# A new order of all pieces on five engines, in a kernel of four graph-attention layers on one core

## The chip, the cores and the metric

The kernel runs on one core of a Trainium2 chip. The metric is device time in microseconds, from the first to the last instruction of one launch. A core has five engines with a queue of instructions each: TensorE (PE; matmuls, with its weight loads as PEld), VectorE (DVE), ScalarE (ACT), GpSimd (POOL) and SyncE (SP), which here only issues transfers (DMA). Every queue runs in the order in which it is written; queues wait for one another by semaphores.

## The reference

Eight graphs of 1024 nodes with 128 features go through four attention layers, each with a residual and a layer norm. Cut to what matters:

```python
def layer01(x, adj, a):        # L0 and L1
    e = leaky_relu(einsum('bid,bjd,kd->bkij', x, x, a), 0.2)
    s = where(adj == k + 1, e[:, k], -9e15)     # k = 0..3
    return softmax(s) @ x
def layer2(x, adj):            # 4 heads
    xp = x @ W.T + b
    s = leaky_relu(a_src[:, :, None, :] + a_dst[:, :, :, None], 0.2)
    return softmax(s + where((adj > 0) | eye, 0, -inf)) @ xp
def layer3(x, adj):            # 8 heads
    e = leaky_relu(e_i[..., None] + e_j[..., None, :], 0.2) * exp(-0.1 * (max(adj) - adj))
    return elu(softmax(where(adj == 0, -inf, e)) @ h)
x = layernorm(x + layer(x, adj))   # after each of the four
```

adj holds zeros and ones, with 1/64 of ones. The kernel tests that on the device (the flag) and has a second, general path behind a branch, which doesn't run with these inputs.

## The kernel before

**Pieces.** The nodes of a graph are eight tiles of 128. The work of a graph is cut into pieces, each a small function on one engine, named for what it does, with the layer, the graph and the tile or head as arguments.

Layers 0 and 1, per tile i: `scores` (PE, lines 1910 and 1915, into the one score bank `sp`), `lift` (ACT, L745), `row_max` (DVE, L1164), `expo` (ACT, L762), `weights_turned` (PE, L1927), `pt_copy` (one half on ACT, L770, one on DVE, L1176), `weighted` (PE, L1946, into `pv`), `finish` (DVE, L1186 to 1192: residual and statistics), `root` (POOL, L549 and 551) and `normal` (POOL, L559: the scaling, into XB or XC). `scores` of tile i + 1 waits for `row_max` of tile i. A layer begins with `rows_turned` (PE, L1885), two halves of four transposed tiles of XA or XB, which for layer 1 wait for each tile's `normal`; then `xt` (ACT, L736) and `scaled` (DVE, L1157) copy them. `edge_tile` (DVE, L1151) turns a tile of the adjacency into `other`, `square` (ACT) tests it, `edges_turned` (PE, L1935) and `edges` (ACT, L777) make the transposed mask during layer 1.

Layers 2 and 3 (L2 with 4 heads, L3 with 8): `heads_turned` (PE, L1958), `projections` (PE, L1965) and `projected` (DVE), `key_top`, `key_top_spread`, `key_max`, `key_signs`, `shifts` (small ones), `query_rows` (PE, L1973, and ACT, L794, into QR), `products` on DVE (L1313), `cast` (ACT, L811), `residue` (DVE, L1321) and `last_part` (DVE, L1329), which split the values in three bf16 parts, first for k = 1, then for k = 0. `mask_products` (PE, L2000, three groups, each emptied by `mask_sums`, DVE, L1336) needs the parts of k = 1 and the mask. Then per head: `steps` (ACT, L825, five tiles in two parts) and `own_steps` (DVE, L1358, three tiles), `cut` (DVE, L1374, three parts), `products` on PE (L2026 for L2, L2021 for L3, two halves), `take` (DVE, L1348 or 1345, one per half) and `combine` (POOL, L592 to 596). PE's half q of head h + 1 waits for the `take` of half q of head h. `outputs`, `statistics`, `root_half` and `normal_half` end a layer; for L3 `normal_half` is POOL's (L578, into y_out).

**Transfers, on SP:** `load_x`, `load_edges` (L395, a ring of four tiles), `copy_mask` (L401), `restore_blocks` (L407, the mask's diagonal blocks, needed by L3's `mask_products`), `load_query` (L420, one head's rows into a ring of four) and `store` (L438).

**Order.** Each engine has a function `together(ahead, middle, behind)`, the order written out by hand for one round, in which three graphs are at work: the one ahead in layer 0, the middle one in layers 0, 1 and 2, the one behind in 2 and 3. The rounds are called as

```python
together((0, 0), None, None)
together((1, 1), (0, 0), None)
together((2, 2), (1, 1), (0, 0))
with pe.Fori(1, B - 2) as g:
    together((g + 2, g + 2), (g + 1, g + 1), (g, g))
together(None, (7, 7), (6, 6))
together(None, None, (7, 7))
```

So five rounds run in a hardware loop, with four branches back, and the rest is unrolled. Before, a body ends inside L2's heads: on PE with products(L2, 2, 0), on DVE with take(L2, 2, 0), on ACT with pt_copy(0, 4).

## Time and profile before

| | us |
|---|---|
| median of 3 runs | 1640.38 (1639.88 to 1641.62) |
| the profiled execution, its own time | 1640.37 |
| its span, first to last instruction | 1638.4 |
| PE busy | 1410.8 (86%) |
| DVE busy | 1263.6 (77%) |
| ACT busy | 1125.9 (69%) |
| POOL busy | 611.7 (37%) |
| mean granted clock of TensorE | 0.946 |

The span is the program's first to its last instruction; an engine's busy time leaves out waits, branches and semaphore instructions. TensorE's clock has two levels, 2.4 GHz (1.00 in the rows) and 1.2 GHz (0.50). The profile tells for each idle stretch which event ended it ("<- POOL XB L559"); "issue" means that nothing it shows was waited for.

### The profile page before, as it was taken

To read this page: it belongs to the slowest core of one execution; us is meant where nothing else is said; L and a number is where in the kernel's file an instruction comes from. 1 tells how busy PE (TensorE), PEld (TensorE's weight loads), DVE (VectorE), ACT (ScalarE), POOL (GpSimd) and SP (SyncE) were. 2 spreads that over 40 slices of the span, in tenths; PEclk is the share of its full clock that TensorE was granted. 3 is DMA by queue.
4 is the path that set the end of the run, shared out by engine and by line. 5 is a ranking of instruction groups with operands and counts; after the bars stand their busy time and mean duration, and the time that the engine had idled before them with its cause. 6 is when DMAs were issued, how large, how long until landed. Compare 5 with 4: busy or idle time off the path is not lost. (4 is left out here: it accounts for less than half of the span.)

```text
span 1638.4 us, 46338 instructions
## 1 busy us (share of the span) xinstructions
PE 1410.8 (86%) x18300; PEld 1183.0 (72%) x18300; DVE 1263.6 (77%) x2669; ACT 1125.9 (69%) x1409; POOL 611.7 (37%) x766
## 2 busy tenths in 40 slices
PE   3979989999899888998899988999889998997672
PEld 1646968878687777877688776878768686886572
DVE  1535879988799677995789867998679977896696
ACT  2657759875797737985588746987369774884382
POOL 0312340653336431553406523173333645063205
PEclk9999999999999998998899988999989999998797
DMA  3012124130522105131150304213042212202040
GB/s 107 14 65 84 49 50 122 39 106 3 120 53 99 47 18 129 28 116 30 35 138 17 121 10 102 71 40 104 4 120 53 80 65 56 53 2 91 14 96 15
DMA packets 53793, 105.04 MB, mean 64 GB/s; under 512 B 15554, under 2 KB 32067, under 8 KB 52547
## 3 DMA queue, kind: packets, MB, share of 16 engines
q1 hardware_dynamic: 53570, 101.93, 22.2%
q8 instruction: 158, 2.59, 0.7%
q14 instruction: 65, 0.52, 0.1%
HBM read 37.95 MB, written 4.19 MB: 26 GB/s over the span
## 5 line engine op out<-in xcount | busy, mean ns | idle before, releaser
L825 ACT ACTIVATE arena<-Q,kbig 128x1024 fp8e4<-128x1024 f32 x480 | 514.2, 1139 | 52.7 <-PE op L2026 43.0
L1910 PE MATMUL sp<-xT,aT 128*128 128x512 f32 x512 | 252.5, 616 | 22.1 <-DVE nmax L1164 15.9
L1374 DVE TENSOR_TENSOR arena<-arena,mask 128x768 int32<-128x768 int32 (+1 forms) x288 | 254.5, 903 | 20.7 <-issue 11.2
L745 ACT ACTIVATE arena<-sp 128x1024 f32<-128x1024 f32 x128 | 130.3, 1018 | 196.0 <-PE sp L1915 196.0
L2026 PE MATMUL op<-PCf,arena 128*128 128x66 bf16 x6144 | 215.6, 199 | 36.4 <-issue 19.0
L2026 PEld LDWEIGHTS op<-PCf,arena 128*128 128x128 fp8e4 x6144 | 212.7, 101 | 40.8 <-issue 40.4
L592 POOL TENSOR_TENSOR MVf<-MVf,RSf 128x136 f32<-128x136 f32 (+1 forms) x80 | 56.7, 709 | 476.3 <-DVE MVf L1336 444.6
L2000 PE MATMUL pj<-PCf,mask 128*128 128x136 bf16 (+1 forms) x3072 | 219.2, 236 | 14.6 <-DMA mask<-maskN 7.1
L2000 PEld LDWEIGHTS pj<-PCf,mask 128*128 128x128 fp8e4 x3072 | 213.2, 102 | 21.8 <-issue 18.0
L2021 PE MATMUL op<-PCf,arena 128*128 128x102 bf16 x4096 | 202.6, 208 | 13.7 <-DVE arena L1374 10.8
L1164 DVE CUSTOM_DVE_ANT_0 arena<-sp,arena 128x1024 f32<-128x1024 f32 x128 | 156.4, 1222 | 72.5 <-ACT arena L745 68.7
L2021 PEld LDWEIGHTS op<-PCf,arena 128*128 128x128 fp8e4 x4096 | 194.5, 97 | 22.9 <-issue 14.7
L1358 DVE TENSOR_SCALAR arena<-Q,kneg 128x1024 fp8e4<-128x1024 f32 x288 | 207.0, 775 | 0.3
L549 POOL TENSOR_SCALAR vare<-mv 128x1 f32<-128x1 f32 x128 | 46.4, 363 | 421.4 <-DVE mv L1192 421.4
L762 ACT ACTIVATE arena<-arena,nmax 128x1024 f32<-128x1024 f32 x128 | 146.3, 1143 | 18.9 <-DVE nmax L1164 18.8
L1910 PEld LDWEIGHTS sp<-xT,aT 128*128 128x128 f32 x512 | 88.4, 193 | 94.4 <-issue 64.9
L1927 PE MATMUL ptp<-identf,arena 128*128 128x128 f32 x1024 | 134.7, 275 | 12.2 <-issue 10.5
L1946 PE MATMUL pv<-XB,arena 128*128 128x128 f32 x1024 | 128.0, 279 | 5.5 <-ACT maskN L777 5.5
L1946 PEld LDWEIGHTS pv<-XA,arena 128*128 128x128 f32 x1024 | 121.2, 192 | 13.8 <-issue 6.7
L1946 PE MATMUL pv<-XA,arena 128*128 128x128 f32 x1024 | 126.1, 277 | 4.4 <-DVE Z L1186 4.4
L1927 PEld LDWEIGHTS ptp<-identf,arena 128*128 128x128 f32 x1024 | 112.7, 142 | 21.3 <-issue 17.3
L1946 PEld LDWEIGHTS pv<-XB,arena 128*128 128x128 f32 x1024 | 119.8, 192 | 8.0 <-ACT maskN L777 6.9
(132 smaller groups left out, 2085.6 us busy)
## 6 DMA issues: line engine op xcount, KB each, us to landing
Q<-QR SPq DMA_DIRECT2D x96, 512.0 KB, 5.0
adj_in<-in_adj_dram SPq DMA_DIRECT2D x64, 512.0 KB, 6.0
mask<-maskN SPq DMA_DIRECT2D x8, 1024.0 KB, 5.3
XA<-in_x_dram SPq DMA_DIRECT2D x8, 512.0 KB, 5.0
out_dram<-y_out SPq DMA_DIRECT2D x8, 512.0 KB, 4.6
mask<-maskN SPq DMA_DIRECT2D x8, 128.0 KB, 4.4
att<-in_L_gnn_a_dram SPq DMA_DIRECT2D x16, 0.1 KB, 1.5
a<-in_L_gnn_a_dram SPq DMA_DIRECT2D x8, 0.5 KB
```

Of the source, the lines that this page charges most:

```text
L745: act.activation(E[i % 2], SP, ACT.Relu, scale=SLOPE - 1.0).then_inc(s.lift_done, 1)
L762: act.activation(P[i % 2], E[i % 2], ACT.Exp, scale=-1.0, bias=nmax[:, i:i + 1], accum_out=den[:, i:i + 1]).then_inc(s.p_ready, 1)
L825: act.activation(G[:, h % 2, j, :], Q[n % NQ][:, :], ACT.Relu, scale=STEEP, bias=kbig[:, j, h:h + 1], saturate=False).then_inc(s.relu_done, 1)
L1164: dve.tensor_tensor_reduce(out=E[i % 2], in0=SP, in1=E[i % 2], scale=-1.0, scalar=3e38, op0=ALU.add, op1=ALU.min, accum_out=nmax[:, i:i + ...
L1358: dve.tensor_scalar(G[:, h % 2, j, :], Q[n % NQ][:, :], kneg[:, j, h:h + 1], None, ALU.is_gt, saturate=False).then_inc(s.own_done, 1)
L1374: dve.tensor_tensor(G_bits[:, h % 2, words], G_bits[:, h % 2, words], mask_bits[:, words], ALU.bitwise_and).then_inc(s.g_ready, 1)
L1910: pe.matmul(SP[:, n * HALF:(n + 1) * HALF], aT[:, 128 * i:128 * i + 128], xT[:, n * HALF:(n + 1) * HALF], start=True, stop=False)
L1927: mm = pe.transpose(PTP[:, 128 * j:128 * j + 128], P[i % 2][:, 128 * j:128 * j + 128], identf[:, :])
L1946: mm = pe.matmul(PV[:, 0:D], PT[i % 2][:, 128 * j:128 * j + 128], src[:, j, :], start=(j == 0), stop=(j == T - 1))
L2000: mm = pe.matmul(PJ[:, H * W * (i - i0):H * W * (i - i0 + 1)], mask[:, j, 128 * i:128 * i + 128], pc[:, j, :, n, W:2 * W], start=(j == 0 a ...
L2021: mm = pe.matmul(room, G[:, h % 2, j, 128 * i:128 * i + 128], pc[:, j, h, :, :].rearrange("p n k -> p (n k)"), start=(j == 0), stop=(j == ...
L2026: mm = pe.matmul(room, G[:, h % 2, j, 128 * i:128 * i + 128], pc[:, j, h, n, :], start=(j == 0 and n == 0), stop=(j == T - 1 and n == NP - 1))
```

## The change

The tables of calls in `together` are written anew on all five engines, after a search with lengths and release times read from a trace, those of GpSimd and of the transfers taken at the upper end. No piece is added, dropped or altered, but for one wait. The general path's `in_turn` has small shifts too, which don't run. What the prediction speaks of:

- The round is cut elsewhere: its end lies now behind L3's query_rows (PE), products(L3, 0) (DVE), cast(L3, 0, 1) (ACT), L2's root halves (POOL) and the first three L3 query loads (SP). The rest of L2's heads and L3's beginning, which stood at the head of the next round for `behind`, stand now at the end for `middle`, and layer 0's tiles 3 to 7 for `ahead`.
- PE: the L3 mask products 0 stand ahead of the second half of rows_turned, the mask products 1 ahead of scores 0.
- POOL: each scaling of XB stands right behind its root.
- SP: both last edge transfers go out ahead of the diagonal blocks and the store.

```diff
@@ SyncE, together @@
                 if ahead:
                     load_edges(*ahead, 6)
+                    load_edges(*ahead, 7)
+                if middle:
+                    restore_blocks(middle[0])
                 if behind:
                     store(*behind)
-                if ahead:
-                    load_edges(*ahead, 7)
+                if middle:
+                    load_query(L3, middle[0], 0)
+                    load_query(L3, middle[0], 1)
+                    load_query(L3, middle[0], 2)
...
@@ VectorE, key_signs @@
+                dve.wait_ge(s.xp_done, 3 * b + 3)
```

TensorE, from the query rows of L3 on, before, in the unrolled round behind the loop (graph 6 in L3, graph 7 in layers 0 and 1). pv<-XA is weighted of layer 0, sp<-identf,XB rows_turned, pj<-PCf,mask the mask products, sp<-xT,aT and sp<-other the scores:

```order
L1973 MATMUL op<-xTb,wq_rep 128x512 x2
L1946 MATMUL pv<-XA,arena 128x128 x16
L1885 MATMUL sp<-identf,XB 128x128 x4
L1935 MATMUL pv<-identb,other 128x128 x8
L1885 MATMUL sp<-identf,XB 128x128 x4
L2000 MATMUL pj<-PCf,mask 128x136 x72
L1910 MATMUL sp<-xT,aT 128x512 x2
L1915 MATMUL sp<-other,identb 128x512 x2
L2000 MATMUL pj<-PCf,mask 128x136 x72
```

The same place of the changed kernel; here, at the end of the loop, stands the branch too:

```order
L1979 MATMUL op<-xTb,wq_rep 128x512 x2
L2320 REGISTER_ALU
L2320 COMPARE_AND_BRANCH
L1952 MATMUL pv<-XA,arena 128x128 x8
L1891 MATMUL sp<-identf,XB 128x128 x4
L1952 MATMUL pv<-XA,arena 128x128 x8
L2006 MATMUL pj<-PCf,mask 128x136 x72
L1941 MATMUL pv<-identb,other 128x128 x8
L1891 MATMUL sp<-identf,XB 128x128 x4
L2006 MATMUL pj<-PCf,mask 128x136 x72
L1916 MATMUL sp<-xT,aT 128x512 x2
```

The first mask products moved ahead of the second half of XB, the second ahead of the scores, and the branch to the end of the query rows.

SyncE at the end of the loop's body, before (L395 is load_edges, L438 the store, L407 the diagonal blocks, L420 a query load; ISA rows are waits):

```order
L395 ISA
L395 DMA adj_in<-in_adj_dram 128x1024
L75 ISA
L438 ISA
L438 DMA out_dram<-y_out 128x8x128
L75 REGISTER_ALU
L395 ISA
L395 DMA adj_in<-in_adj_dram 128x1024
L503 REGISTER_ALU
L503 COMPARE_AND_BRANCH
```

And now:

```order
L395 DMA adj_in<-in_adj_dram 128x1024
L75 REGISTER_ALU x2
L407 DMA mask<-maskN 128x8x128
L75 ISA
L438 ISA
L438 DMA out_dram<-y_out 128x8x128
L420 DMA Q<-QR 128x1x1024 x3
L502 REGISTER_ALU
L502 COMPARE_AND_BRANCH
```

The last edge transfer moved ahead of the store, and the diagonal blocks and three query loads came into the body's end.

## Rows read from the trace of the kernel before

**Rows 1.** Busy times by stretch: us, PE, PEld, DVE, ACT, POOL, clock, DMA, GB/s.

```profile
227.97:412.97 185.00, 170.62 (x2287) 143.84 (x2286) 157.70 (x333) 140.69 (x177) 80.10 (x95) 0.98 0.25 71
608.54:803.75 195.21, 175.44 (x2286) 148.26 (x2286) 157.21 (x333) 140.31 (x177) 78.48 (x95) 0.95 0.24 67
```

**Rows 2.** Timeline, start, us, instruction [idle <- releaser], L3's beginning in the loop.

```profile
604.46 1.99 PE L1973 MATMUL op<-xTb,wq_rep 128*128 128x512 f32 x4
...
605.92 5.35 POOL L559 TENSOR_SCALAR XB<-Z,mv,rstd 128x128 f32<-128x128 f32 x4
...
606.07 1.21 DVE L1313 TENSOR_TENSOR UVf<-XP,UVf 128x1024 f32<-128x1024 f32 x1
606.28 1.95 PE L1946 MATMUL pv<-XA,arena 128*128 128x128 f32 x16
...
609.36 1.33 DVE L1321 TENSOR_TENSOR RSf<-UVf,PCf 128x1088 f32<-128x1088 f32 x1
...
612.01 1.29 DVE L1329 TENSOR_TENSOR PCf<-RSf,PCf 128x1088 bf16<-128x1088 f32 x1
612.34 3.02 POOL L559 TENSOR_SCALAR XB<-Z,mv,rstd 128x128 f32<-128x128 f32 x1 [0.22 <-POOL rstd L551]
...
615.41 0.48 PE L1885 MATMUL sp<-identf,XB 128*128 128x128 f32 x1 [3.08 <-POOL XB L559]
...
619.40 0.47 PE L1885 MATMUL sp<-identf,XB 128*128 128x128 f32 x1 [3.51 <-POOL XB L559]
...
619.71 7.23 PE L2000 MATMUL pj<-PCf,mask 128*128 128x136 bf16 x72
...
628.97 4.88 PE L2000 MATMUL pj<-PCf,mask 128*128 128x136 bf16 x72
```

**Rows 3.** TensorE by stretch: us, PE busy, granted clock, DMA, GB/s.

```profile
618.00:628.00 10.00, 8.60 (x76) 0.63 0.70 177
...
768.00:778.00 10.00, 7.61 (x170) 0.66 0.02 4
```

**Rows 4.** Timeline at a branch back of the loop.

```profile
762.30 3.12 PE L2026 MATMUL op<-PCf,arena 128*128 128x66 bf16 x96
...
765.08 1.15 ACT L762 ACTIVATE arena<-arena,nmax 128x1024 f32<-128x1024 f32 x1 [0.45 <-DVE nmax L1164]
...
768.65 1.83 DVE L1374 TENSOR_TENSOR arena<-arena,mask 128x768 int32<-128x768 int32 x2 [2.76 <-issue]
...
769.28 2.25 PE L2026 MATMUL op<-PCf,arena 128*128 128x66 bf16 x38 [3.87 <-issue]
772.64 6.22 PE L2026 MATMUL op<-PCf,arena 128*128 128x66 bf16 x154 [1.11 <-issue]
```

**Rows 5.** Timeline of the same pieces, unrolled.

```profile
194.29 6.06 PE L2026 MATMUL op<-PCf,arena 128*128 128x66 bf16 x192
...
203.62 1.58 PE L1946 MATMUL pv<-XA,arena 128*128 128x128 f32 x12
```

**Rows 6.** Timeline at the store and the last edge tile, in the loop.

```profile
743.14 0.41 SPq L438 DMA_DIRECT2D out_dram<-y_out  x1
...
743.95 0.33 SPq L395 DMA_DIRECT2D adj_in<-in_adj_dram  x1
...
749.33 0.69 DVE L1151 TENSOR_SCALAR other<-adj_in 128x1024 bf16<-128x1024 int32 x1 [4.21 <-DMA adj_in<-in_adj_dram]
...
751.14 7.55 PE L2026 MATMUL op<-PCf,arena 128*128 128x66 bf16 x192 [3.03 <-DVE arena L1374]
```

**Rows 7.** Line 1151 in the whole span: idle time ahead of it, times.

```profile
  DMA adj_in<-in_adj_dram: 24.3, 8
```

**Rows 8.** Timeline of TensorE at L3's beginning, unrolled.

```profile
224.20 1.98 PE L1973 MATMUL op<-xTb,wq_rep 128*128 128x512 f32 x4
...
247.77 4.88 PE L2000 MATMUL pj<-PCf,mask 128*128 128x136 bf16 x72
```

**Rows 9.** Line 559 in the whole span: duration ns, min/median/max.

```profile
L559 POOL TENSOR_SCALAR XB<-Z,mv,rstd x64: 784/1916/3191, 51.2 to 1388.5; 128x128 f32<-128x128 f32 x64
```

More of the change, by code:

```diff
@@ L1483, in together @@
                 if behind:
-                    residue(L3, behind[0], 1)
+                    last_part(L3, behind[0], 1)
                 if middle:
@@ L1487, in together @@
                 if behind:
-                    last_part(L3, behind[0], 1)
-                    products(L3, behind[0], 0)
+                    residue(L3, behind[0], 0)
                     own_steps(L3, *behind, 0)
-                    cut(L3, behind[0], 0, 0)
+                    mask_sums(L3, behind[0], 0)
+                    last_part(L3, behind[0], 0)
+                    cut(L3, behind[0], 0, 2)
                 if middle:
@@ L1494, in together @@
                 if behind:
-                    residue(L3, behind[0], 0)
+                    cut(L3, behind[0], 0, 0)
+                    cut(L3, behind[0], 0, 1)
                 if middle:
@@ L1539, in together @@
                     cut(L3, behind[0], 3, 1)
+                    own_steps(L3, *behind, 4)
+                    cut(L3, behind[0], 4, 0)
+                    cut(L3, behind[0], 4, 2)
+                if middle:
+                    row_max(1, *middle, 3)
+                if behind:
+                    mask_sums(L3, behind[0], 2)
+                    take(L3, behind[0], 3, 0)
                 if middle:
@@ L1585, in together @@
                 if behind:
+                    own_steps(L3, *behind, 7)
                     take(L3, behind[0], 6, 0)
+                    cut(L3, behind[0], 7, 0)
+                if middle:
+                    pt_copy(1, middle[0], 5)
+                if behind:
+                    take(L3, behind[0], 6, 1)
                     cut(L3, behind[0], 7, 2)
-                    cut(L3, behind[0], 7, 0)
                     cut(L3, behind[0], 7, 1)
-                    take(L3, behind[0], 6, 1)
                 if middle:
@@ L1605, in together @@
                     edge_tile(*ahead, 1)
+                if behind:
+                    outputs(L3, behind[0], 1)
+                if ahead:
+                    row_max(0, *ahead, 0)
+                if middle:
+                    finish(1, middle[0], 7)
+                if ahead:
                     edge_tile(*ahead, 2)
@@ L1645, in together @@
                 if ahead:
+                    finish(0, ahead[0], 1)
                     pt_copy(0, ahead[0], 2)
@@ L1660, in together @@
                 if middle:
-                    last_part(L2, middle[0], 0)
-                    cut(L2, middle[0], 1, 0)
-                    own_steps(L2, *middle, 1)
-                    cut(L2, middle[0], 1, 1)
+                    take(L2, middle[0], 0, 0)
                 if ahead:
@@ L2115, in together @@
                     products(L3, behind[0], 2, 1)
+                    mask_products(L3, behind[0], 2)
                 if middle:
-                    weighted(1, middle[0], 1)
-                    scores(1, *middle, 4)
+                    edges_turned(middle[0], 1)
+                    scores(1, *middle, 3)
                 if behind:
@@ L2126, in together @@
                 if middle:
+                    weights_turned(1, middle[0], 2)
+                    edges_turned(middle[0], 2)
+                    scores(1, *middle, 4)
+                if behind:
+                    products(L3, behind[0], 4, 0)
+                if middle:
+                    weights_turned(1, middle[0], 3)
                     weighted(1, middle[0], 2)
@@ L2148, in together @@
                 if middle:
-                    weighted(1, middle[0], 4)
-                    scores(1, *middle, 7)
                     edges_turned(middle[0], 5)
@@ L2168, in together @@
                     weighted(1, middle[0], 6)
-                if ahead:
-                    rows_turned(0, ahead[0], 1)
+                if behind:
+                    products(L3, behind[0], 7, 1)
                 if middle:
                     edges_turned(middle[0], 7)
-                    heads_turned(L2, middle[0], 0)
                 if ahead:
@@ L2188, in together @@
                 if ahead:
-                    scores(0, *ahead, 2)
+                    weighted(0, ahead[0], 0)
                 if middle:
@@ L2197, in together @@
                 if ahead:
-                    weighted(0, ahead[0], 0)
                     scores(0, *ahead, 3)
```

552 lines of the change are left out of this document (261 added, 291 removed).

## The prediction

> **What bounds the kernel now.** I cut the span at the issues of the diagonal blocks' copy (line 407), one per graph, and read the busy times between them: 185.00 us in the unrolled round from 227.97 on, 195.21 in the loop round from 608.54 on [rows 1]. In the loop round TensorE is busy 175.4 of 195.2 us, VectorE 157.2, ScalarE 140.3, GpSimd 78.5. TensorE bounds most of it, and VectorE, which has a small gap after nearly every instruction, is close behind. So only a wait of TensorE can be turned into time, and I went through the timeline of one loop round for TensorE's idle stretches. Three places carry nearly all of them.
>
> **The turn of the rows of layer 1.** Layer 1 starts by transposing XB, and the last two tiles of XB come late from GpSimd: TensorE waits 3.08 and 3.51 us for them [rows 2]. GpSimd is late because its four scalings (line 559) stand in one bunch of 5.35 us, behind which the roots of tiles 6 and 7 and two more scalings wait, the first of 3.02 us [rows 2]. After that idleness the granted clock is at its lower level, 1.2 GHz: it averages 0.63 from 618 to 628 [rows 3], and the first group of mask products takes 7.23 us where the next, of the same 72 matmuls, takes 4.88 [rows 2]. The place costs some 9 us, in each of seven rounds.
>
> **The loop's branch.** At the end of each loop body TensorE stands 3.87 us with nothing that it waits for, and shortly after 1.11 more; VectorE stands 2.76, ScalarE no more than 0.45 and that for VectorE's result [rows 4]. The clock then averages 0.66 [rows 3]. From the start of the second of these products to the start of the weighting behind the fourth, 762.30 to 778.69, it is 16.4 us; unrolled it is 194.29 to 203.62, 9.3 [rows 4, 5]. A branch back costs 7.1 us, and there are four (the entry and the exit of the loop show no such gap).
>
> **The transfer behind the store.** The last edge tile waits in SyncE's queue behind the store of the output, which waits for GpSimd. Its transfer goes out at 743.95, right behind the store at 743.14; VectorE converts it at 749.33 after a wait of 4.21, and TensorE, needing a cut that stands behind it on VectorE, waits 3.03 [rows 6]. VectorE's waits of this kind sum to 24.3 us over 8 [rows 7]. In the rounds 0 to 5 TensorE's gaps there are 1.86, 3.16, 3.03, 2.60, 2.69 and 2.75, together 16.1. In rounds 2 to 4 the clock falls too, and the next two heads' halves take 7.55 instead of 6.06 [rows 5, 6].
>
> **The change part by part.** No instruction is added or taken away; all is order. The wait that key_signs gets (xp_done) is one that key_max, ahead of it on VectorE, has passed: nothing. The round is also cut at another point: the loop's end lies now behind the L3 query rows instead of inside L2's heads.
>
> (a) Layer 1's start. TensorE now does the first mask products of L3 between weighted 7 and the second half of rows_turned, and the second ahead of scores 0; GpSimd scales tiles 2 to 5 as each root is done instead of in a bunch. I replay it from the end of L3's query rows, Q = 606.45 [rows 2]. Before, both mask products and scores 0 are done at 628.97 + 4.88 = 633.85, Q + 27.4; unrolled, from 226.18 to 252.65, Q + 26.5 [rows 8]. After, without a branch: VectorE's products start at Q - 0.4 and take 1.21 [rows 2], a copy of PT 0.8, the other products 1.2, residue 1.33, finish 6 about 1.0, last_part 1.29 [rows 2]; so the mask products may start at Q + 6.5. ScalarE's cast between residue and last_part (1.2) lies under finish. TensorE: weighted 6 (1.95 [rows 2]) and the first rows, then weighted 7 from Q + 4.6, when finish 6 has emptied the bank, to 6.6. Mask products 4.88 to 11.5. Under them, finish 7 to Q + 7.5, root 7 to 8.6 and its scaling, for which I take the upper 3.02 [rows 2], to 11.6. Turned edges and rows to 12.7 (1.2), mask products to 17.6, scores 0 (2.4) to Q + 20.0. It saves 6.5 us. This holds for three rounds (before the loop, the first of the loop, the one behind it): 19.5.
>
> (b) The same with the branch at Q, four rounds. TensorE begins 3.9 later, has another gap of about 1, and runs weighted 6 and the rows at the lower clock, 5.2 instead of 2.6; VectorE's residue starts 2.8 later. Weighted 6 and rows end near Q + 10, weighted 7, at a clock that comes back, near 12, mask products 16.9, edges and rows 18.1, mask products 23, scores 25.4. That is 2 less than before, and the 7.1 at the old place are gone: 9.1 a round, 36.4.
> Where the branch falls into work that waits for GpSimd anyway, part of it is covered; that cover is the point of the new place. Were nothing covered, (b) would be 4 x 6.5 = 26 (the gap moved at full price).
>
> (c) The store stands now behind the two last edge transfers and the diagonal blocks. The stall goes: 16.1 of gaps, and 1.4 for each of three falls of the clock, 20. Late next is the take of head 1, behind own_steps and cuts. What is queued behind the store now are the first Q loads of L3; they wait in any case for L3's query rows, some 60 us behind the store at 743.14 [rows 6].
>
> (d) L2's heads. TensorE now does P(0,0) to P(2,1) with only the last mask products between them. VectorE then has own steps, an edge tile, three cuts, mask sums and another edge tile (6.7 us) ahead of the take on which head 1 waits, against 6.2 us of products: 0.5 to 0.9 of idleness, and 0.9 for a turned tile moved behind: I take a loss of 1.5 a round; it was about 0 before.
>
> (e) The middle, the L3 heads beside layer 1. Before, TensorE is idle there about 3.3 us in 75, VectorE 2.5; ScalarE is loaded nearly as much. Such a stretch can hardly get shorter by another order, but can get longer. Replaying one round roughly by the durations above, I get the first scores of the next graph 1 to 2 us later after scores 0 than before. I take a loss of 1.5 a round. Nothing in the trace shows the new order's waits, so I bound it: from a gain of 3 (all idleness there gone) to a loss of 6 (one more gap like that of the XB tiles, 3.08 and 3.51, in each round).
>
> (f) The first and the last round hold one graph each, in chains that the order hardly touches: 0, from -5 to +5.
>
> The sum: 19.5 + 36.4 + 20 - 7 x 1.5 - 7 x 1.5 = 54.9. The profiled execution spans 1638.4 us, its own time is 1640.37, and the median of the runs 1640.38, so I go from 1640.4: 1585.5, **1585**.
>
> **The rivals.** *Everything fits*: the order costs nothing in (d) and (e) and, as ScalarE and VectorE come to layer 1 with a head's steps more done, gains 1 us a round in the middle: 1640.4 - 76 - 7, about 1557. For it speaks that VectorE is idle 28 us a round in gaps of over 0.6 us; against it, that the middle has none of them.
>
> *The middle gives part of it back*: up to 6 us in (e): 1585 + 7 x 4.5 = 1617. For it speaks that three engines are full there and that the release times of a different order fall elsewhere.
>
> *Nothing is covered*: the XB tiles are as late as before, because GpSimd's operations last longer beside other work of VectorE (784 to 3191 ns for the same scaling [rows 9]). Then (a) gives 0 and (b) 4 x 2: 1640.4 - 8 - 20 + 21 = 1633; with (d) and (e) a little worse, 1637 to 1643, no change. Against it: in the new order tiles 2 to 5 are out of the way, and 4.88 us of work stands in the gap.
>
> *Slower*: VectorE's row maxima of layer 1 come later between the L3 cuts, and scores i + 1 waits for row maximum i in the only score bank. One such piece of VectorE (1.3 us) on the path for each of eight tiles is 10.4 us a round, 73 in seven: 1640.4 - 55 + 73 = 1658. It decides from 55 / 7 = 7.8 us a round, 1 us a tile. Against it: TensorE has another head's product to do in nearly every such place.
>
> *The branch grows*: ScalarE, which shows no stall now, stands as VectorE does, 2.8 us in four rounds: +11, about 1596, inside the range. For it speaks that the body starts at another place of ScalarE's program; against it, that ScalarE's body is as short as before and stood still at none of the four branches [rows 4]. The Trainium skill, "Runtime: NRT & Kernel Launch", section on instruction fetch mechanics, says that a taken branch to a target outside the two pages at hand has to fetch it by DMA before the engine goes on. The rows agree in kind (TensorE and VectorE, with the long bodies, stand 3.87 and 2.76 us); by that rule the stall stays with the branch wherever it is put, and ScalarE may come to have one.
>
> **How the numbers follow.** The forecast and its neighbours from 1565 to 1602 hold 0.50, the good case 0.15, the middle's loss (1602 to 1637) 0.22, no change 0.05, slower 0.08. The range of 1552 to 1625 leaves out the last two and a little at both ends. Within 0.2% of 1640 is what a measurement of this kernel cannot tell from no change, 1637.1 to 1643.7: faster 0.87, same 0.05, slower 0.08.
>
> **What would show it.** (a) PE's waits for line 559's XB shrink from about 6.6 to under 1 a round. (b) TensorE still stands near 4 us four times, now between L3's query rows and weighted 6, and mask products start some 12 us behind it. (c) VectorE's wait for adj_in falls from 24 to about 0. (d, e) Waits for VectorE's cuts and takes grow by a few us a round. The period in the loop falls from 195 to about 184, that of an unrolled round from 185 to about 180. I am wrong if the middle has new gaps of over 1 us at many tiles, or if the mask products, too, come after XB's last tile.

## The result, and the profile after

The changed kernel runs in 1537.45 us (median of 4 runs, 1537.02 to 1538.78), the kernel before, timed beside it, in 1641.0 (1639.88 to 1641.84). The ratio is 0.937, with an interval of 0.936 to 0.939. The gain is 103 us where 55 were forecast, so the time lies below the range (1552 to 1625). The direction was right, the size was not.

The page of the kernel after: busy time of the two fullest engines, and the granted clock of TensorE in 40 slices.

```profile
PE 1377.7 (90%) x18202; PEld 1159.2 (75%) x18300; DVE 1262.2 (82%) x2669; ACT 1123.9 (73%) x1409; POOL 597.9 (39%) x766
PEclk9999999999999999999999999999999999999696
```

VectorE does the same 1262 us of work in a shorter span. TensorE's busy time falls from 1410.8 to 1377.7: the same work, less of it at the lower clock. Busy times by round of the kernel after, cut at the issues of the mask's copy (line 401), which answer to [rows 1]: one unrolled round, two rounds of the loop.

```profile
core 0: us, PE busy (x) PEld busy (x) DVE busy (x) ACT busy (x) POOL busy (x), PEclk, DMA share, GB/s
315.86:490.46 174.60, 167.87 (x2274) 142.38 (x2288) 156.63 (x334) 140.17 (x177) 77.37 (x94) 1.00 0.27 75
666.03:841.63 175.60, 167.95 (x2274) 142.17 (x2287) 156.96 (x333) 140.02 (x177) 76.15 (x94) 1.00 0.27 75
841.63:1018.93 177.30, 169.54 (x2274) 143.71 (x2287) 156.93 (x333) 140.02 (x177) 76.18 (x94) 0.99 0.27 74
```

A loop round takes 175.6 us instead of 195.2. TensorE is busy 168.0 instead of 175.4 and idle 7.6 instead of 19.8: 12.2 us of the gain are waits, 7.4 are clock. Cut at the same copy, the seven periods were 180.7, 184.9, 196.6, 195.0, 194.4, 194.6 and 186.5; they are 174.6, 174.6, 175.6, 175.6, 177.3, 177.5 and 172.6. Only the last graph alone is slower, by 3.3 us.

The timeline of one loop round after, at layer 3's beginning, some rows left out. The query rows (line 1979) end at Q = 751.97 and the branch follows. Line 1952 is weighted, 1891 rows_turned, 2006 the mask products, 1916 and 1921 the scores, 2027 layer 3's products, 558 the scaling of XB. This answers to [rows 2].

```profile
749.99 1.98 PE L1979 MATMUL op<-xTb,wq_rep 128*128 128x512 f32 x4
753.53 1.69 PE L1952 MATMUL pv<-XA,arena 128*128 128x128 f32 x13 [1.56 <-issue]
...
754.96 1.29 DVE L1323 TENSOR_TENSOR RSf<-UVf,PCf 128x1088 f32<-128x1088 f32 x1 [0.18 <-DVE UVf L1315]
...
756.47 0.49 PE L1952 MATMUL pv<-XA,arena 128*128 128x128 f32 x3 [1.25 <-issue]
...
759.59 4.88 PE L2006 MATMUL pj<-PCf,mask 128*128 128x136 bf16 x72
...
763.74 1.08 POOL L558 TENSOR_SCALAR XB<-Z,mv,rstd 128x128 f32<-128x128 f32 x1 [0.22 <-POOL rstd L550]
...
764.75 0.61 PE L1891 MATMUL sp<-identf,XB 128*128 128x128 f32 x4
765.23 4.88 PE L2006 MATMUL pj<-PCf,mask 128*128 128x136 bf16 x72
...
769.95 1.92 PE L1916 MATMUL sp<-xT,aT 128*128 128x512 f32 x4
...
771.93 0.38 PE L1921 MATMUL sp<-other,identb 128*128 128x512 bf16 x1
772.14 3.04 PE L2027 MATMUL op<-PCf,arena 128*128 128x102 bf16 x64
```

XB's last tile is scaled in 1.08 us under the first mask products; line 1891 doesn't wait, and no mask product is at the lower clock. The branch shows on TensorE as 1.56 and 1.25 us, on VectorE as 0.18, where [rows 4] have 3.87, 1.11 and 2.76. The granted clock around two of the four branches:

```profile
750.00:766.00 16.00, 12.88 (x137) 11.21 (x137) 13.36 (x25) 11.80 (x15) 8.98 (x9) 1.00 0.66 135
924.00:942.00 18.00, 14.60 (x131) 12.71 (x130) 12.90 (x30) 10.60 (x14) 8.99 (x9) 0.91 0.59 120
```

In two of the rounds it stays at the upper level (2.4 GHz) throughout, in the two of 177.3 and 177.5 us it falls for a moment, where [rows 3] have 0.66 behind a branch. The end of layer 2's heads, answering to [rows 6], and line 1152 over the span, answering to [rows 7]:

```profile
725.75 0.68 DVE L1152 TENSOR_SCALAR other<-adj_in 128x1024 bf16<-128x1024 int32 x1
...
726.40 0.42 SPq L438 DMA_DIRECT2D out_dram<-y_out  x1
```

```profile
L1152 DVE TENSOR_SCALAR other<-adj_in x64: 659/683/695, 24.2 to 1256.1; 128x1024 bf16<-128x1024 int32 x64
its engine sat idle before it (us, times) until:
  DMA adj_in<-in_adj_dram: 0.8, 2
```

The edge tile waits for nothing; 24.3 us of such waits are 0.8.

Put beside each other, one loop round from Q to Q (from 606.45 before, from 751.97 after), with the prediction's share:

| stretch of a loop round | before | after | gain | forecast |
|---|---|---|---|---|
| Q to the end of scores 0 and mask products 1 | 27.4 | 20.3 | 7.1 | 2.0 |
| to the first scores of the next graph | 68.1 | 66.6 | 1.5 | -1.5 with the next |
| to the first product of layer 2 | 37.8 | 38.5 | -0.7 | |
| L2's heads, P(0,0) to P(3,1) | 44.1 | 32.8 | 11.3 | 8.5 (7.1 + 2.9 - 1.5) |
| to Q | 18.0 | 17.4 | 0.6 | 0 |

### The profile page after: what moved, and what is told of

Its sections match the earlier page's. It is cut to its first block and busy times, and to the rows that moved or that the text cites. A ratio compares the mean times of both kernels' runs of the same rounds, so it can differ in the third digit from the quotient of the medians.

```text
span 1536.7 us, 46198 instructions
## 1 busy us (share of the span) xinstructions
PE 1377.7 (90%) x18202; PEld 1159.2 (75%) x18300; DVE 1262.2 (82%) x2669; ACT 1123.9 (73%) x1409; POOL 597.9 (39%) x766
## 5 line engine op out<-in xcount | busy, mean ns | idle before, releaser
L1916 PE MATMUL sp<-xT,aT 128*128 128x512 f32 x512 | 256.3, 624 | 27.0 <-DVE nmax L1165 18.8
L548 POOL TENSOR_SCALAR vare<-mv 128x1 f32<-128x1 f32 x128 | 68.9, 538 | 397.7 <-DVE mv L1193 397.7
L2006 PE MATMUL pj<-PCf,mask 128*128 128x136 bf16 (+1 forms) x3072 | 205.1, 227 | 12.2 <-issue 6.5
L1360 DVE TENSOR_SCALAR arena<-Q,kneg 128x1024 fp8e4<-128x1024 f32 x288 | 213.3, 796 | 0.0
L2027 PEld LDWEIGHTS op<-PCf,arena 128*128 128x128 fp8e4 x4096 | 197.8, 98 | 19.6 <-issue 14.2
L2006 PEld LDWEIGHTS pj<-PCf,mask 128*128 128x128 fp8e4 x3072 | 198.8, 98 | 18.2 <-issue 15.7
L2032 PEld LDWEIGHTS op<-PCf,arena 128*128 128x128 fp8e4 x6144 | 193.8, 97 | 11.1 <-issue 10.6
L2032 PE MATMUL op<-PCf,arena 128*128 128x66 bf16 x6144 | 195.8, 193 | 7.1 <-DVE RSf L1350 7.0
L1952 PE MATMUL pv<-XA,arena 128*128 128x128 f32 x1024 | 131.8, 283 | 19.2 <-issue 10.0
L1952 PEld LDWEIGHTS pv<-XA,arena 128*128 128x128 f32 x1024 | 125.2, 198 | 27.5 <-issue 20.6
```

The source lines that it names most:

```text
L1360: dve.tensor_scalar(G[:, h % 2, j, :], Q[n % NQ][:, :], kneg[:, j, h:h + 1], None, ALU.is_gt, saturate=False).then_inc(s.own_done, 1)
L1916: pe.matmul(SP[:, n * HALF:(n + 1) * HALF], aT[:, 128 * i:128 * i + 128], xT[:, n * HALF:(n + 1) * HALF], start=True, stop=False)
L1952: mm = pe.matmul(PV[:, 0:D], PT[i % 2][:, 128 * j:128 * j + 128], src[:, j, :], start=(j == 0), stop=(j == T - 1))
L2006: mm = pe.matmul(PJ[:, H * W * (i - i0):H * W * (i - i0 + 1)], mask[:, j, 128 * i:128 * i + 128], pc[:, j, :, n, W:2 * W], start=(j == 0 a ...
L2027: mm = pe.matmul(room, G[:, h % 2, j, 128 * i:128 * i + 128], pc[:, j, h, :, :].rearrange("p n k -> p (n k)"), start=(j == 0), stop=(j == ...
L2032: mm = pe.matmul(room, G[:, h % 2, j, 128 * i:128 * i + 128], pc[:, j, h, n, :], start=(j == 0 and n == 0), stop=(j == T - 1 and n == NP - 1))
```

## The experiments

All ran beside the kernel before (medians of 1637.8 to 1641.0 us). Theory: the gain is the three waits that the prediction named, each worth its own price. What had to be settled was why 48 us more came.

### The loop's branch

**e1_before_unrolled** and **e2_after_unrolled**: all five loops written out, in the kernel before and in the changed one.

```diff
-            with pe.Fori(1, B - 2) as g:
+            for g in range(1, B - 2):
```

> The kernel before, its five loop rounds written out, so that no branch back runs; the order is untouched. Theory 1 (a branch back costs 7.1 us in the old place, gap and fallen clock together, four times): 1640 - 28 = 1612. Rival (fetching straight code stalls as much, or the gap is made up by later waits): 1635 to 1640.

> The changed kernel, its loop written out. Theory 1 (at the new place the branch costs little, since its fetch runs while queued work is done: periods of 175.6, 175.6, 177.3 and 177.5 against 174.6 unrolled, 7 to 8 us in all): 1530. Rival (a branch costs 7.1 wherever it stands, and the order hides nothing of it): 1537 - 28 = 1509.

Measured: 1601.9 us (ratio 0.977, 0.975 to 0.978) and 1534.1 (0.935, 0.933 to 0.937). Four branches cost 39 us before, 9.8 each and not 7.1, so e1's gain was 10 us beyond its theory. In the changed order they cost 3.4, less than the two intervals tell apart, although TensorE still stands 2.8 us at each; e2's theory had 7 to 8. Unrolled against unrolled, 1601.9 to 1534.1, the order alone is worth 68.

**e3_before_newcut**: in the kernel before only the loop's end moves, to the changed kernel's places on all engines (on SyncE to behind the diagonal blocks, with one of the three query loads). **e4_after_oldcut** and **e5_after_pecut**: in the changed kernel it moves back, on TensorE, VectorE, ScalarE and GpSimd, and on TensorE alone. The heads of e4's and e5's edits:

```diff
@@ TensorE, together, at its head @@
+                if behind:
+                    products(L2, behind[0], 2, 1)
+                if middle:
+                    scores(0, *middle, 5)
...
```

> The kernel before with its own order of work, but the loop's end moved to the new places on all engines (TensorE: behind L3's query rows; VectorE: behind the first products of L3; ScalarE: behind the cast (0, 1); GpSimd: behind L2's root halves; SyncE: behind the diagonal blocks). Theory 1: 1640 - 28 + 4 to 8 = 1616 to 1620. Rival (place doesn't matter): 1638 to 1642.

> The changed kernel with the same order of work, but the loop's end put back to the old places on TensorE, VectorE, ScalarE and GpSimd (TensorE: behind the first half of L2's head 2; VectorE: behind its take; ScalarE: behind pt_copy 4; GpSimd: behind the scaling of tile 1). SyncE is left. Theory 1: the dear branch comes back, 1537 + 4 x 7.1 - 7.5 = 1558. Rival (the place doesn't matter, the order of work does all): 1537 to 1540.

> The changed kernel with TensorE's loop end alone at the old place (behind the first half of L2's head 2); the other engines keep the new one. Theory 1a (TensorE's own fetch is the price: at the old place it comes behind many short matmuls and a wait, so nothing is queued to cover it): the whole price comes back, 1555 to 1559. Theory 1b (VectorE's 2.8 us matter as much): 1543 to 1550. Rival (the price lies with another engine): 1537 to 1540.

Measured: e3 1621.4 (0.989, 0.986 to 0.992), e4 1558.6 (0.951, 0.949 to 0.953), e5 1558.2 (0.950, 0.948 to 0.952). The place is worth 20 us before and 21 after, and in the changed kernel TensorE's loop end alone is worth as much as all four, so it is TensorE's branch that costs. At e5's branch TensorE stands once:

```profile
728.87 4.56 PE L2032 MATMUL op<-PCf,arena 128*128 128x66 bf16 x96 [4.70 <-issue]
```

These 96 matmuls of bf16 take 4.56 us there and 3.18 in the changed kernel: the clock fell.

**e9_after_cut1**: TensorE's loop end one piece earlier, ahead of the query rows.

```diff
@@ TensorE, together @@
+                if behind:
+                    query_rows(L3, behind[0])
...
-                    query_rows(L3, middle[0])
```

> The changed kernel with TensorE's loop end one piece earlier: ahead of L3's query rows (four fp32 matmuls, 2 us) instead of behind them, so that a tiny matmul, which waits for VectorE, is the last before the branch. Theory 1c (the fetch goes on while queued matmuls run, so the gap is the fetch less the work queued ahead of the branch): the gap is 2 us longer, and the clock falls in each of the four: 1537 + 4 x (2 to 5) = 1545 to 1557. Rival (the place in the round decides, not the work just ahead): 1535 to 1540.

Measured: 1547.6 (0.942, 0.940 to 0.945), 10 us more than the changed kernel. TensorE behind the branch, then ScalarE and VectorE:

```profile
756.03 3.61 PE L1979 MATMUL op<-xTb,wq_rep 128*128 128x512 f32 x4 [2.97 <-issue]
```

```profile
759.68 1.02 ACT L794 ACTIVATE QR<-op 128x1024 f32<-128x1024 f32 x1 [5.15 <-PE op L1979]
...
761.86 1.29 DVE L1323 TENSOR_TENSOR RSf<-UVf,PCf 128x1088 f32<-128x1088 f32 x1 [4.08 <-ACT PCf L811]
```

With the 2 us of query rows ahead of the branch TensorE stands 1.56 us and, 1.69 us of work later, 1.25 more. With the query rows behind it, it stands 2.97 us in one stretch. Added up that is nearly the same (2.81 and 2.97), so the query rows hide little of the stall, and e9's expectation, a gap 2 us longer, is not borne out: the first stretch is 1.4 us longer, and the second is gone. What differs comes behind it. In e9 the query rows run at the lower clock, wholly or in part, in all four rounds (3.01, 3.61, 3.78 and 3.57 us instead of 1.98). And they end later after what they wait for: ScalarE waits 5.15 us for them, and VectorE then 4.08 for ScalarE, where the changed kernel has 0.48 and 0.18. How the 10 us divide between these two no run shows. The Trainium skill, "Runtime: NRT & Kernel Launch", section on instruction fetch mechanics, has a taken branch whose target lies outside the two pages at hand fetch it by DMA before the engine goes on; the traces agree in that the stall goes with the branch (4.70, 2.97, 1.56 and 1.25), while the price of four branches goes from 24 us (e5 against e2) to 3.4 with what stands around them.

### The last edge transfer

**e6_before_edge**: in the kernel before only the last edge transfer moves ahead of the store. **e7_after_store**: in the changed kernel the store moves back ahead of it.

```diff
@@ SyncE, together (e6; e7 is the reverse, in the changed kernel) @@
+                    load_edges(*ahead, 7)
                 if behind:
                     store(*behind)
-                if ahead:
-                    load_edges(*ahead, 7)
```

> The kernel before, with the last edge transfer moved ahead of the store on SyncE, nothing else. Theory 2 (that wait is 16.1 us of TensorE's gaps and some 4 of clock): 1640 - 16 to 20 = 1620 to 1624. Rival (VectorE and ScalarE are as late there for other reasons, so the gap only moves): 1634 to 1640.

> The changed kernel with the store back ahead of the last edge transfer (then the diagonal blocks). Theory 2: up to 20 us come back, 1550 to 1557. Rival: in the new order the last edge tile is converted so late (behind the takes of head 2) that its transfer has time: 1537 to 1540, and then the gain of this place belongs to VectorE's order as much as to SyncE's.

Measured: e6 1615.3 (0.985, 0.983 to 0.987), a gain of 25 where term (c) had 20. e7 1533.5 (0.936, 0.934 to 0.938): nothing is lost. It is 4 us below the changed kernel, but the intervals overlap. SyncE and VectorE in e7:

```profile
709.46 0.42 SPq L438 DMA_DIRECT2D out_dram<-y_out  x1
710.42 1.25 SPq L395 DMA_DIRECT2D adj_in<-in_adj_dram  x1
```

```profile
725.06 0.68 DVE L1152 TENSOR_SCALAR other<-adj_in 128x1024 bf16<-128x1024 int32 x1
```

The transfer goes out at 710.4 and VectorE wants it at 725.1. In the kernel before those are 743.95 and 749.33 less its wait of 4.21 [rows 6]. The changed kernel has two cures for one wait, SyncE's order and VectorE's later piece; either alone does. The 4 us go with the clock: e7's loop rounds take 175.1 to 175.7, none 177, and at all four of its branches the clock stays at the upper level. That the store's place does this is not shown, as one of e7's four executions took 1538.1 at a mean granted clock of 0.968 (the others 0.974 and 0.975).

### The beginning of layer 3, one piece at a time

**e8_after_mask**: in the changed kernel TensorE's mask products 0 move behind both halves of rows_turned.

```diff
@@ TensorE, together @@
-                if behind:
-                    mask_products(L3, behind[0], 0)
...
                     rows_turned(1, middle[0], 1)
                 if behind:
+                    mask_products(L3, behind[0], 0)
```

> The changed kernel with L3's first mask products on TensorE behind both halves of the XB rows, ahead of the second mask products, nothing else. Theory 3 (the mask products cover the wait for XB's last tiles): TensorE idles 4 to 5 us in seven rounds and the clock falls in some, 1537 + 28 to 40 = 1565 to 1577. Rival (the rounds have slack that takes it up): 1537 to 1545.

Measured: 1586.7 (0.968, 0.966 to 0.970), a loss of 49 us, 7 a round, where 28 to 40 was expected. TensorE waits 3.39 us for XB, and VectorE then 7.29 for the first mask products.

**e10_before_mask**: in the kernel before TensorE's two mask products move to the changed kernel's places. **e13_before_sums**: the same, and VectorE's mask_sums of half 0 ahead of scaled(1, 0).

```diff
@@ TensorE, together (e10, e13) @@
-                    edges_turned(middle[0], 0)
-                    rows_turned(1, middle[0], 1)
                 if behind:
                     mask_products(L3, behind[0], 0)
                 if middle:
-                    scores(1, *middle, 0)
+                    edges_turned(middle[0], 0)
+                    rows_turned(1, middle[0], 1)
                 if behind:
                     mask_products(L3, behind[0], 1)
                 if middle:
+                    scores(1, *middle, 0)
@@ VectorE, together (e13 alone) @@
+                    mask_sums(L3, behind[0], 0)
...
-                    mask_sums(L3, behind[0], 0)
```

> The kernel before, with two pieces of TensorE moved: L3's mask products 0 ahead of the turned edges and the second half of the XB rows, mask products 1 ahead of scores 0. Theory 3 (the cover alone is the gain): scores 0 end at about Q + 21 instead of Q + 27.4 in seven rounds, and the clock holds: 1640 - 40 to 50 = 1590 to 1600. Rival (GpSimd's bunch of four scalings keeps XB's last tiles as late, and other engines follow): 1615 to 1630.

> The kernel before with TensorE's two mask products between the scores (as in e10, 1645.4 us), and VectorE's mask_sums of half 0 moved ahead of scaled(1,0). Theory one: in e10 the second mask product waited 1.80 us for MVf, because mask_sums(0) stood behind scaled(1,0) on VectorE; with that wait gone the second mask product follows scores(0,1) at once, 7 starts times 1.8 us are saved: about 1632, between 1625 and 1635. Rival: VectorE sets the pace through this stretch whatever TensorE does, the piece only moves a wait: 1640 to 1646.

Measured: e10 1645.4 (1.0025, 1.001 to 1.004), a loss of some 4 us where 10 to 50 of gain was expected; both theories missed. The timeline of e10:

```profile
618.88 4.88 PE L2000 MATMUL pj<-PCf,mask 128*128 128x136 bf16 x72 [2.33 <-DVE PCf L1329]
...
624.04 0.92 PE L1885 MATMUL sp<-identf,XB 128*128 128x128 f32 x4
625.63 0.49 DVE L1157 TENSOR_SCALAR aT<-xT,a 128x512 f32<-128x512 f32 x1 [1.65 <-ACT xT L736]
626.03 0.58 DVE L1336 COPY MVf<-pj 128x408 f32<-128x408 f32 x1
...
626.76 6.32 PE L2000 MATMUL pj<-PCf,mask 128*128 128x136 bf16 x72 [1.79 <-DVE MVf L1336]
...
637.81 3.20 PE L1910 MATMUL sp<-xT,aT 128*128 128x512 f32 x4 [2.54 <-DVE nmax L1164]
```

The cover works: XB isn't waited for (the long waits of [rows 2] are gone). But the first mask products wait 2.33 us for VectorE's last_part, and the second wait for the bank that VectorE empties (MVf), whose copy stands there behind scaled; the clock falls and they take 6.32, and scores 1 wait 2.54 for row maximum 0: in the kernel before, the second mask products stood between scores 0 and scores 1 [rows 2] and covered that wait. The waits changed their owner. e13 moves that one piece of VectorE: 1626.8 (0.993, 0.990 to 0.995), 19 us better than e10, as its first theory had it. So the mask products' cover needs VectorE's order with it. (In e13's expectation "follows scores(0,1)" is a slip: no scores stand between the two mask products.)

**e16_after_sums**: the opposite in the changed kernel, mask_sums of half 0 behind scaled(1, 1).

```diff
@@ VectorE, together @@
-                    mask_sums(L3, behind[0], 0)
...
                     scaled(1, middle[0], 1)
                 if behind:
+                    mask_sums(L3, behind[0], 0)
```

> The changed kernel with one piece of VectorE moved: mask_sums of half 0 of layer 3 stands behind scaled(1,1) instead of ahead of it. Theory one: the second mask product then comes to wait for MVf as in e10 (1.8 us there), and PE has no slack for it: 2 to 3 us in each of 7 rounds, 1551 to 1558. Rival: its input is there early enough in the changed order, the piece has slack: 1537 to 1541.

Measured: 1585.8 (0.968, 0.965 to 0.972). The direction is theory one's, but the loss is 48 us, three times the expected. GpSimd, VectorE and TensorE in e16:

```profile
784.39 4.94 POOL L558 TENSOR_SCALAR XB<-Z,mv,rstd 128x128 f32<-128x128 f32 x1 [0.22 <-POOL rstd L550]
784.72 1.29 DVE L1331 TENSOR_TENSOR PCf<-RSf,PCf 128x1088 bf16<-128x1088 f32 x1
...
785.92 0.95 DVE L1376 TENSOR_TENSOR arena<-arena,mask 128x768 int32<-128x768 int32 x1
786.79 0.48 DVE L1158 TENSOR_SCALAR aT<-xT,a 128x512 f32<-128x512 f32 x1
787.19 1.55 DVE L1376 TENSOR_TENSOR arena<-arena,mask 128x512 int32<-128x512 int32 x2
...
789.39 0.33 PE L1891 MATMUL sp<-identf,XB 128*128 128x128 f32 x1 [3.48 <-POOL XB L558]
...
791.51 6.15 PE L2006 MATMUL pj<-PCf,mask 128*128 128x136 bf16 x72 [1.79 <-DVE MVf L1338]
```

The wait of 1.79 for MVf is the one expected. The other was not: the same scaling of XB, 1.08 us in the changed kernel, takes 4.94 here. In the changed kernel VectorE comes to mask_sums just then and stands for 0.35 us; GpSimd's scaling ends at 764.82 and VectorE's next two-input operation begins at 765.00. In e16 VectorE has no gap from 784.7 to 788.7, and GpSimd's operation ends 0.6 us behind that stretch. TensorE waits 3.48 for it. The Trainium skill, "SBUF — State Buffer", section "Who interferes with whom", says that GpSimd reads and writes through ports that it shares with VectorE, that a VectorE operation with two inputs in SBUF contends with a GpSimd operation that reads there, and that the shared pair is an exclusive lock. The trace agrees, and here the wait lasts through five of VectorE's operations, one of which (scaled) has a single tensor as input. That the ports are the cause is argued from this; no run tests it apart.

### The whole beginning, and SyncE

**e11_before_three**: e10, with GpSimd's scalings of tiles 4 and 5 each behind its root, the edge transfer and the loop ends. **e14_before_front**: in the kernel before the whole beginning of layer 3 in the changed order on TensorE, VectorE, ScalarE and GpSimd. **e15_before_all**: the same with the edge transfer and the loop ends. e14's edit on VectorE, in part:

```diff
                     own_steps(L3, *behind, 0)
+                    mask_sums(L3, behind[0], 0)
+                    last_part(L3, behind[0], 0)
+                    cut(L3, behind[0], 0, 2)
...
-                    mask_sums(L3, behind[0], 0)
-                    cut(L3, behind[0], 0, 2)
-                    cut(L3, behind[0], 0, 1)
```

> The kernel before with three things of the change and nothing else: the two mask products as in the run above and GpSimd's scalings 2 to 4 ahead of the next roots; the last edge transfer ahead of the store; the loop's end at the new places. Theory 4 (the three add up, the rest of the new order is worth 10 to 15): 1640 - 45 - 25 - 20 = 1550. Rival (they overlap, and the middle of the round, where no gain was expected, carries 30 or more): 1565 to 1580.

> The kernel before with the whole beginning of layer 3's gradient (query rows to scores(1,0) and mask products of half 1) in the changed kernel's order on TensorE, VectorE, ScalarE and GpSimd; loop end and transfers where they were. Theory one: what e10 and e11 lacked is VectorE's and ScalarE's order there. The changed kernel takes 20.3 us from the query rows to scores(1,0) where the kernel before took 27.4 with the branch in it; without the branch's move some 4.5 to 6.5 us are saved in 7 starts: about 1600, between 1592 and 1608. Rival: the beginning cannot start sooner because its inputs from layer 2's end come late, and what is won there is waited for behind it: 1628 to 1642.

> The same as e14_before_front, and the last edge transfer ahead of the store (25 us when alone, e6) and the loop ends of all engines at the changed kernel's places (19 us when alone, e3). Theory one: the three gains are of three different waits and add up: about 1600 less 44, 1556, between 1548 and 1565; the 11 to 28 us left to 1537 are then the order of the rest of the round. Rival: they overlap, as in e11 (1606), and the order of the rest of the round carries most: 1575 to 1600.

Measured: e11 1606.2 (0.978, 0.974 to 0.981), e14 1653.7 (1.010, 1.007 to 1.013), e15 1614.1 (0.985, 0.982 to 0.987). All expectations missed: the changed order of four engines makes the kernel before slower by 13. ("Gradient" in e14's expectation is a slip for layer 3's beginning; the kernel has no gradient.) Rows of e15 give the reason.

```profile
799.75 0.39 SPq L389 DMA_DIRECT2D XA<-in_x_dram  x1
800.18 3.41 SPq L420 DMA_DIRECT2D Q<-QR  x3
...
808.15 5.30 ACT L824 ACTIVATE arena<-Q,kbig 128x1024 fp8e4<-128x1024 f32 x5 [6.50 <-DMA Q<-QR]
810.37 0.69 DVE L1371 TENSOR_TENSOR arena<-arena,mask 128x512 int32<-128x512 int32 x1 [5.86 <-ACT arena L824]
...
815.84 3.73 PE L1907 MATMUL sp<-xT,aT 128*128 128x512 f32 x4 [8.44 <-DVE nmax L1161]
```

Three transfers of query rows (load_query of layer 3, heads 1 to 3; the expectations call them key rows) stand behind the load of XA in SyncE's queue, and that load waits until layer 0 has let go of XA. ScalarE waits 6.50 us for them, VectorE 5.86 for ScalarE, TensorE 8.44 for VectorE. The changed kernel issues them ahead of that load.

**e17_all_keys**: e15 with the three transfers ahead of the load. **e18_after_keys**: the changed kernel with them behind it; two of the three cross the loop's end with that.

```diff
@@ SyncE, together (e17; e18 is the reverse, in the changed kernel) @@
-                if ahead:
-                    load_x(*ahead)
                 if behind:
                     load_query(L3, behind[0], 1)
                     load_query(L3, behind[0], 2)
                     load_query(L3, behind[0], 3)
+                if ahead:
+                    load_x(*ahead)
```

> e15_before_all with one move on SyncE: the key-row transfers 1, 2 and 3 of layer 3 stand ahead of the load of XA, as in the changed kernel. Theory one: ScalarE's wait of 6.5 us for a key row (Q) in each round, behind which VectorE (5.9 us) and TensorE (8.4 us) stand, goes, and TensorE gains most of it in 7 rounds: 1614 less 35 to 50, 1564 to 1579. Rival: other inputs are as late, the wait changes its name only: 1600 to 1614.

> The changed kernel with the key-row transfers 1, 2 and 3 of layer 3 behind the load of XA, as in the kernel before. Theory one: ScalarE then waits for the key rows of blocks 1 to 3 in the densest stretch, 5 to 7 us in 7 rounds: 1572 to 1586. Rival: the load of XA is free early in the changed order, the transfers are late by 1 us only: 1537 to 1547.

Measured: e17 1572.2 (0.960, 0.958 to 0.963), 42 us less than e15; e18 1590.1 (0.971, 0.969 to 0.973), 53 more than the changed kernel. Theory one held in both (e18 4 us beyond its bound). The rows of e18, and ScalarE's waits at this line over its whole span:

```profile
789.35 0.40 SPq L389 DMA_DIRECT2D XA<-in_x_dram  x1
789.80 5.85 SPq L420 DMA_DIRECT2D Q<-QR  x4
...
800.79 5.30 ACT L825 ACTIVATE arena<-Q,kbig 128x1024 fp8e4<-128x1024 f32 x5 [9.53 <-DMA Q<-QR]
...
808.49 3.78 PE L1916 MATMUL sp<-xT,aT 128*128 128x512 f32 x4 [9.01 <-DVE nmax L1165]
```

```profile
  DMA Q<-QR: 44.7, 6
```

In the changed kernel four of these transfers go out from 753.12 on and the load of XA at 765.06; ScalarE waits for none.

The same cuts as in the table of the result, in one loop round of each run, show where these runs won and lost. "Middle and behind" is what stands between the end of scores 0 (or mask products 1) and the first product of layer 2.

| loop round from Q at | start | middle and behind | L2's heads | to Q |
|---|---|---|---|---|
| before, 606.45 | 27.4 | 105.8 | 44.1 | 18.0 |
| e10, 611.67 | 23.6 | 110.3 | 42.3 | 18.0 |
| e14, 610.06 | 19.3 | 115.0 | 44.0 | 18.2 |
| e17, 767.74 | 20.3 | 110.2 | 32.6 | 17.8 |
| e18, 776.59 | 20.0 | 117.0 | 32.8 | 17.4 |
| changed, 751.97 | 20.3 | 105.1 | 32.8 | 17.4 |

The start gets shorter in every one of them, and the middle gives it back: with the old order of the middle, 105.8 become 110.2 or more. A part of this can be named. There is one score bank, so scores 1 wait until row maximum 0 has been taken. In the kernel before, mask products 1 stood between them; in e10 and e17, where they don't any more, TensorE stands 2.54 us. The changed order has 64 products of layer 3 there instead (772.14, 3.04 us), and no wait. In e14 and e18 the late query transfers come on top (6.99 and 9.01 us at the same place). Only the changed order of the middle, with the transfers in time, holds 105.1 behind a start of 20.3. The busy times of this stretch, before, in e17 and in the changed kernel:

```profile
633.85:739.68 105.83, 102.09 (x1143) 84.04 (x1143) 98.76 (x202) 94.13 (x119) 47.36 (x61) 1.00 0.25 74
```

```profile
788.00:898.17 110.17, 103.99 (x1144) 85.22 (x1145) 97.96 (x201) 93.87 (x119) 47.50 (x61) 0.98 0.25 76
```

```profile
772.31:877.41 105.10, 101.79 (x1134) 84.18 (x1141) 96.31 (x200) 94.22 (x121) 41.89 (x56) 1.00 0.26 82
```

**e12_after_best**: the changed kernel unrolled, with e7's order of the store.

> The changed kernel, its loop written out and the store ahead of the last edge transfer and the diagonal blocks. Each alone gave 3 to 4 us. If they are different things they add: 1529 to 1531. If both only kept TensorE's clock from falling at the branch: 1533 to 1535.

Measured: 1532.6 (0.933, 0.931 to 0.936), no different from e2 (1534.1) and e7 (1533.5). With a loop, e7 has the lowest median.

## Why the prediction was wrong

**What bounds the kernel** was read rightly: TensorE, and the three places of its waits. After, its waits at XB are none in the round shown, at the edge tile none, at the branch 2.8 us.

**(a) The start of layer 1 without a branch** held in size. In the three rounds it takes 20.5, 19.5 and 19.4 us (one of them from the query rows' end at 401.63 to scores 0's at 421.14); forecast were 20.0. But the replay took it to be TensorE's and GpSimd's order. e10, e13, e16 and e18 show that the gain also rests on one piece of VectorE and on three transfers of SyncE; take any one piece away (e8, e16, e18) and 48 to 53 us are lost.

**(b) The branch at Q** is a step that failed. "TensorE begins 3.9 later, has another gap of about 1, and runs weighted 6 and the rows at the lower clock": measured are 1.56 and 1.25 us and the upper clock, and mask products start at Q + 7.6 and not 12. The start took 20.3 us in two of the four rounds and 22.0 and 22.2 in the others, not 25.4; against the kernel before the four gained 24 us where 8 were forecast. I had carried the price of a branch from a place where little was queued to one with 2 us of fp32 matmuls ahead of it; e9 shows that this piece's place alone is worth 10 us, though the idle time is nearly the same with it and without. "The branch grows" on ScalarE fell too.

**The 7.1 for the old place** was also low: e1 gives 9.8 a branch in the kernel before.

**(c) The edge transfer** came in at 25 us alone (e6) where 20 stood. Its reason was only half: in the changed kernel VectorE's later conversion covers it as well (e7).

**(d) L2's heads** were to lose 1.5 a round. They lose 0.2 to 0.5. With neither the branch nor a late edge tile they take 32.30 us in the old order, and in the new one 32.76:

```profile
176.36:208.66 32.30, 32.04 (x850) 30.64 (x848) 26.28 (x52) 19.52 (x23) 11.05 (x12) 1.00 0.01 3
```

```profile
701.81:734.57 32.76, 32.05 (x848) 30.52 (x847) 27.61 (x55) 21.13 (x25) 19.36 (x20) 1.00 0.10 24
```

e17, with the old order of the heads in a loop round, has 32.57. Over seven rounds the heads went from 280.1 to 229.2 us, a gain of 51 where branch, transfer and loss together were to give 38: some 8 are the loss that wasn't there, 5 the two prices that were too low.

**(e) The middle** was to lose 1.5 a round and, with the stretch behind it, gained 0.7. That is 8 us over seven rounds (3.5 of them in the last) where 10.5 were to be lost, a difference of 19. The prediction held that a stretch where three engines are full can hardly gain by another order. The table of the runs shows what this left out: the shorter start changes the middle too, with its old order it would have lost 4.4 a round (e17), and the new order is worth 5.1 there. VectorE's gaps of over 0.6 us fell from 28.2 to 8.8 a round, but that was at the start and in L2's heads; in the middle itself they grew from 0.7 to 3.3, so its work had room there. The rival "everything fits" (1557) was nearer on both (d) and (e).

Added over the seven rounds of both traces, the start gained 17 us more than forecast (16 by (b)), the heads 13, the middle with what is behind it 19, the last stretch to Q 3, where nothing was forecast; the first and the last graph, (f), lost 5. That is 47, and the spans differ by 101.7 where 54.9 were forecast. The prediction also left out a part of the change: it saw that the query transfers stand behind the store and wait anyway, and not that three of them now stand ahead of the load of XA, which e18 prices at 53 us. And its signs don't follow from its own sum: by the terms a loop round goes to 186 us and an unrolled one to 179, not 184 and 180; measured are 175.6 to 177.5 and 174.6.

**The rivals**: "nothing is covered" is what e8 and e16 look like, where TensorE waits 3.39 and 3.48 us for XB, though neither falls all the way back. "Slower" didn't occur, but a wait for a row maximum in the only score bank, which it speaks of, is what held back e10 and e17, once in a round and not at each of eight tiles (2.54 us). In the changed kernel, besides the branch's, TensorE has one gap of over 1 us in the round from 666.03 on, 1.10, for a row maximum too.

**Open** is which pieces of the middle make the last 35 us between e17 (1572) and the changed kernel. The traces place them: start and L2's heads are as long in both to 0.2 us, and the middle with what is behind it is 5.1 us a round longer in e17. There TensorE waits 2.54 (row maximum 0 of layer 1), 1.26 and 1.04, where the changed order has none, 1.10 and none, and its granted clock is 0.98; no run moved these pieces one at a time.

## What to carry to other kernels

Where an order sits this tight, the gains of its parts don't add: a piece of 0.6 us on one engine, or one transfer's place in a queue, was worth as much as half of the whole change, and copying four engines' order without the fifth's made things slower. So for each stretch that a change shortens, write down every input's engine and queue, the transfers' too, before pricing it. Cut each trace at the same points and compare stretch by stretch: what one order wins at the start another stretch can give back, as the middle did here. And price a loop's branch at its new place, by what is queued ahead of it and by who waits for what stands behind it, not by its old gap.

## What the runs showed of the hardware

- TensorE's idle time at a branch back was 3.87 and 1.11 us (kernel before), 4.70 (e5), 2.97 (e9) or 1.56 and 1.25 (changed kernel), by where it stood; the whole price of four branches was 39 us (kernel before), 24 (e5 against e2) or 3.4 (changed kernel).
- The same idle time, split or in one piece, left the clock differently: after 1.56 and 1.25 us at the branch it stayed at 1.00, behind 1.39 and 1.53 in another round it fell to a mean of 0.91 over 18 us, and after 2.97 in one piece (e9) the next matmuls took 3.61 us instead of 1.98.
- A scaling on GpSimd of 1.08 us took 4.94 beside an unbroken run of VectorE's operations, and ended 0.6 us behind that run.
